# A two-layer Perceiver kernel: the opening of its first stage, the row stores and the expert loop of its last, in another order

### Which function is being tuned?

```
x: (16, 64, 512), ctx: (16, 1601, 512)
# first stage
x1 = layernorm(x)
energy = einsum('bcn,bmn->bcm', x1, ctx); attn = softmax(energy, -1)
attn = attn / (1e-9 + attn.sum(axis=1, keepdims=True))
x_r = einsum('bcm,bmn->bcn', attn, ctx)
t = x1 - (conv_w @ x_r + conv_b);  x = x + x1 + relu(batchnorm(t))
# kept for layer 1: s = K*s + ctx[t], averaged over t (a weighted sum of the context rows)
...
# last stage, 1024 tokens, 8 experts of width 256, two chosen by token
h = layernorm(x); g = softmax(h @ gate_w.T); the two best of g + gate_b
y_e = (silu(h @ W1[e].T) * (h @ W3[e].T)) @ W2[e].T
x = x + shared(h) + sum over the two chosen e of g[e] * y_e
```

### Which lines change?

The constants lose their own block and are made by GpSimd inside the first stage. Two of the eight x tiles are loaded first, then the first context pieces, then the other six tiles; small weights go behind the first pair's context. The scan of powers comes first on VectorE; wcol is made from two small matmuls, one turning and a scan of 12. Only two tiles are normalised ahead of the pairs; each later tile is normalised and turned inside a pair. In the last stage the row stores are issued ahead of the last four experts' weights, the gather of tile i+3 ahead of the scatter of tile i, and shared and routed additions take turns.

```diff
 # first stage, order of TensorE
         for j in range(LEAD):
             yield ("T", 0, j)
+        yield ("N", 0, 0)
...
                 if j == 0:
                     yield ("S", p, 0)
+                    if p + 1 < NP:
+                        yield ("N", p + 1, 0)
...
-            for q in range(2):
-                half = slice(q * NP // 2, (q + 1) * NP // 2)
-                sp.dma_start(g.X[:, half, :], xv[:, half, :]).then_inc(s_x[q], 16)
+            sp.dma_start(g.X[:, 0:FIRST, :], xv[:, 0:FIRST, :]).then_inc(s_x[0], 16)
             for p in range(NP):
                 for c in range(4):
+                    if p == 0 and c == 1:
+                        sp.dma_start(g.X[:, FIRST:NP, :], xv[:, FIRST:NP, :]).then_inc(s_x[1], 16)
...
+            normal(0, range(FIRST))
+            for p in range(FIRST):
+                normalise(p)
+
+            dve.wait_ge(s_wp, 1)
+            nc.vector.tensor_copy(wrev[:, 0:2], out[:, 0:2]).then_inc(s_wc, 1)
+            dve.wait_ge(s_wf, 1)
+            nc.vector.tensor_copy(wcol[:, MF:MT], out[:, 17:18])
+            ch.link(nc.vector.tensor_copy(wk[:, 1, 0:1], out[:, 16:17]))
+            ch.link(nc.vector.tensor_tensor_scan(wcol[:, MF - 1::-1], wk[:, 0, :], wk[:, 1, :], 0.0,
+                                                 ALU.mult, ALU.add))
+            normal(1, range(FIRST, NP))
...
-            for i in range(MT):
-                first, step = (T - 1 + M - 1 - i - MF * (P - 1), MF) if i < MF else (0, 1)
-                last = nc.tensor.matmul(out[:, i:i + 1], wrow[0:1, first:first + step * (P - 1) + 1:step],
+            for n, (first, step) in enumerate(((T - 1 + M - 1 - (MF - 1) - MF * (P - 1), MF), (0, 1))):
+                last = nc.tensor.matmul(out[:, n:n + 1], wrow[0:1, first:first + step * (P - 1) + 1:step],
                                         g.ones[0:1, 0:1], start=True, stop=True)
...
+            def normal_columns(p):
+
+                if p == 0:
+                    pe.wait_ge(s_wc, 1)
+                    nc.tensor.matmul(out[:, 16:18], g.flip[:], wrev[:, 0:2], start=True, stop=True).then_inc(s_wf, 1)
+                pe.wait_ge(s_xn, p + 1)
+                pe.wait_ge(s_tc[0], STEPS * p + (LEAD if p == 0 else 0))
+                for k in range(KC):
+                    last = nc.tensor.transpose(ring[0][:, k * P:(k + 1) * P], xt[:, p, k * P:(k + 1) * P], g.ident[:])
+                last.then_inc(s_xnt, 1)
 # last stage
             sp.dma_start(rt[:], w["route"]).then_inc(s_rt, 16)
-            for e in range(exp.EARLY, NE):
-                exp.load(sp, w, e)
             for p in range(NP):
                 sp.wait_ge(norm.s_xn, p + 1)
...
                 sp.dma_start(exp.xrows[1 + p * P:1 + (p + 1) * P, :], norm.xn[:, p % 4, :]).then_inc(s_kept[p % 4], 16)
+            for e in range(exp.EARLY, NE):
+                exp.load(sp, w, e)
...
             for i in range(NT):
+                if i + 3 < NT:
+                    gather(i + 3)
                 pool.wait_ge(s_yv, i + 1)
                 pool.indirect_dma_start(exp.yrows, bass.IndirectOffsetOnAxis(ap=dst[:, i:i + 1].bitcast(U32), axis=0),
                                         yv[:, i % 2, :], None).then_inc(s_sc[i % 2], 16)
-                if i + 3 < NT:
-                    gather(i + 3)
...
-            add_shared(0)
+            for p in range(4):
+                add_shared(p)
...
             for a in range(NP):
-                if a == NP // 2:
-                    add_shared(1)
-                dve.wait_ge(s_bk[a], 16)
...
+                if a < 4:
+                    add_shared(4 + a)
+                add_routed(a)
```

More of the change, by code:

```diff
@@ L254, in finish @@
         nc.scalar.activation(dst[:, c:c + self.PC], self.piece[:, n % 2, :], ACT.Copy, bias=-ROUND).then_inc(self.s_w, 1)
[L257 to L288, removed]
@@ new lines, in constants @@
+def constants(pool, g, made, used):
+    pool.memset(g.ident[:], 0.0).then_inc(used, 1)
+    pool.memset(g.ones[:], 1.0).then_inc(used, 1)
+    pool.memset(g.flip[:], 0.0).then_inc(used, 1)
+    pool.memset(g.identb[:], 0.0).then_inc(used, 1)
+    pool.memset(g.causal[:], 0.0).then_inc(used, 1)
+    pool.memset(g.halves[:], 0.0).then_inc(used, 1)
+    pool.wait_ge(used, 6)
+    pool.affine_select(out=g.ident[:], in_=g.ident[:], compare_op=ALU.not_equal, fill=1.0, base=0,
+                       pattern=[[-1, P]], channel_multiplier=1).then_inc(made, 1)
+    pool.affine_select(out=g.flip[:], in_=g.flip[:], compare_op=ALU.not_equal, fill=1.0, base=-(P - 1),
+                       pattern=[[1, P]], channel_multiplier=1).then_inc(made, 1)
+    pool.affine_select(out=g.identb[:], in_=g.identb[:], compare_op=ALU.not_equal, fill=1.0, base=0,
+                       pattern=[[-1, P]], channel_multiplier=1).then_inc(made, 1)
+    for n, off in enumerate((-T, 0, T)):
+        pool.affine_select(out=g.halves[:], in_=g.halves[:], compare_op=ALU.not_equal, fill=0.5, base=off,
+                           pattern=[[-1, P]], channel_multiplier=1).then_inc(made, 1)
+        pool.wait_ge(made, 4 + n)
+    for j in range(2):
+        h = g.causal[j * T:(j + 1) * T, :]
+        pool.affine_select(out=h, in_=h, compare_op=ALU.is_ge, fill=NEG, base=0,
+                           pattern=[[-1, T]], channel_multiplier=1).then_inc(made, 1)
+    pool.wait_ge(made, 8)
@@ L321, in phase_a @@
     kk = sb("kk", [P, 2])
+    wk = sb("wk", [P, 2, MF])
+    FIRST = 2
     wrow = E
@@ L330, in phase_a @@
     s_x, s_cw = [sem(f"x{i}") for i in range(2)], sem("weights")
+    s_made, s_used = sem("constants"), sem("constants_zeroed")
     s_ctx = [[sem(f"ctx{s}{c}") for c in range(4)] for s in range(4)]
@@ L334, in phase_a @@
     s_xt, s_wz, s_wr, s_wp, s_wc = (sem(n) for n in ("xt", "wrow_zero", "wrow", "wcol_psum", "wrev"))
-    s_wf, s_w, s_wt = sem("wflip_psum"), sem("wcol"), sem("wtot")
+    s_wf, s_wt = sem("wflip_psum"), sem("wtot")
     s_t = [sem(f"ctT_psum{i}") for i in range(2)]
@@ L388, in _ @@
                             sp.dma_start(ctx[0:ML, b % 4, MF, :], w["ctx"][b, MF * P:M, :]).then_inc(s_ctx[b % 4][3], 16)
+                if p == 0:
+                    sp.wait_ge(s_pch, 1)
+                    for h in range(2):
+                        sp.dma_start(cw[h * T:(h + 1) * T, h * T:(h + 1) * T], w["conv_wT"]).then_inc(s_cw, 16)
+                    for n, src in enumerate((w["conv_b"], w["bn_gamma"], w["bn_beta"])):
+                        for h in range(2):
+                            sp.dma_start(vec[h * T:(h + 1) * T, n:n + 1], src.rearrange("(c o) -> c o", o=1))\
+                                .then_inc(s_cw, 16)
         @block.gpsimd
         def _(pool):
+            pool.memset(wrow[:, 0:T - 1], 0.0).then_inc(s_wz, 1)
             pool.memset(cw[:], 0.0).then_inc(s_pch, 1)
-            pool.memset(wrow[:, 0:T - 1], 0.0).then_inc(s_wz, 1)
             pool.memset(pick[:], 0.0).then_inc(s_pick, 1)
@@ L396, in _ @@
             pool.memset(pick[:, 31:32], 1.0).then_inc(s_pick, 1)
+            constants(pool, g, s_made, s_used)
             for p in range(NP):
@@ L404, in _ @@
             pool.wait_ge(s_xo, NP // 2)
+            pool.wait_ge(s_made, 8)
         @block.vector
@@ L408, in _ @@
             ch = Chain(dve, s_dch)
[L409 to L422, removed]
             dve.wait_ge(s_k, 1)
@@ L427, in _, with normal @@
             dve.wait_ge(s_wz, 1)
+            dve.wait_ge(s_used, 2)
             nc.vector.tensor_tensor_scan(wrow[:, T - 1:], bc(kk[:, 0:1], P, M), bc(g.ones[:, 0:1], P, M), 0.0,
                                          ALU.mult, ALU.add).then_inc(s_wr, 1)
+            nc.vector.memset(wk[:, 0, 0:1], 0.0)
+            nc.vector.tensor_copy(wk[:, 0, 1:MF], bc(kk[:, 0:1], P, MF - 1))
+            nc.vector.memset(wk[:, 1, 1:MF], 1.0)
+            def normal(q, pairs):
+                n = len(pairs)
+                dve.wait_ge(s_x[q], 16)
+                before = sum(2 * k + 1 for k in (FIRST,)[:q])
+                for p in pairs:
+                    nc.vector.bn_stats(st[:, p, :], g.X[:, p, :]).then_inc(s_stat, 1)
+                dve.wait_ge(s_stat, before + n)
+                for p in pairs:
+                    nc.vector.bn_aggr(mv[:, p, :], st[:, p, :]).then_inc(s_stat, 1)
+                dve.wait_ge(s_stat, before + 2 * n)
+                lot = slice(pairs[0], pairs[-1] + 1)
+                nc.vector.tensor_scalar(sd[:, lot], mv[:, lot, 1], LN_EPS, None, ALU.add).then_inc(s_stat, 1)
+                dve.wait_ge(s_sd, q + 1)
+                ch.link(nc.vector.reciprocal(rstd[:, lot], sd[:, lot]))
@@ new lines, in normalise @@
+            def normalise(p):
+                nc.vector.tensor_scalar(xt[:, p, :], g.X[:, p, :], mv[:, p, 0:1], rstd[:, p:p + 1],
+                                        ALU.subtract, ALU.mult).then_inc(s_xn, 1)
+            normal(0, range(FIRST))
[5 more added lines that the diff above has]
+            nc.vector.tensor_copy(wcol[:, MF:MT], out[:, 17:18])
@@ L430, in _ @@
```

(72 more changed lines are left out.)

### What does the profiler show before the change?

How to read it: one execution, slowest core, us unless ns; L and a number is a source line. 1 busy time by engine, 2 the same in 40 slices (tenths; PEclk the granted TensorE clock), 3 DMA queues, 4 the chain that set the end, 5 groups by cost and what they waited for, 6 DMA issues and landing times. The chain is left out here.

```text
span 1274.2 us, 13813 instructions
## 1 busy us (share of the span) xinstructions
PE 1028.1 (81%) x5046; PEld 540.1 (42%) x5061; DVE 662.5 (52%) x1228; ACT 457.2 (36%) x818; POOL 112.1 (9%) x131
## 2 busy tenths in 40 slices
PE   2999999999993799999858765579875687878784
PEld 1654455444532554555513322445543353333333
DVE  5565465546536244345256898399993351111115
ACT  2343333333412756655427873133432111111100
POOL 4000000000002000000000025300000012122110
PEclk9799999999997999999888997589997699888887
DMA  7405333542304102100010000610003302121115
GB/s 285 194 2 207 143 130 141 207 174 105 135 1 200 65 34 99 67 1 1 1 60 1 1 1 0 257 75 1 1 1 126 142 25 66 50 67 57 59 50 206
DMA packets 22611, 109.43 MB, mean 86 GB/s; under 512 B 3937, under 2 KB 4065, under 8 KB 13586
## 3 DMA queue, kind: packets, MB, share of 16 engines
q1 hardware_dynamic: 18082, 96.45, 19.8%
q0 software_dynamic: 3680, 12.06, 2.9%
q10 hardware_dynamic: 784, 0.04, 0.0%
HBM read 98.31 MB, written 10.23 MB: 85 GB/s over the span
## 5 line engine op out<-in xcount | busy, mean ns | idle before, releaser
L578 ACT ACTIVATE a_ctT<-a_ring 128x512 f32<-128x512 f32 (+1 forms) x208 | 109.8, 579 | 163.6 <-PE a_ring L623 151.6
L450 DVE SCALAR_TENSOR_TENSOR a_acc<-a_ctx,a_wcol,a_acc 128x1024 f32<-128x1024 f32 x96 | 123.3, 1284 | 3.4
L623 PEld LDWEIGHTS a_ring<-ident,a_ctx 128*128 128x128 f32 x768 | 83.7, 142 | 76.0 <-issue 42.2
L657 PE MATMUL a_out<-a_ctx,a_a 128*64 128x512 f32 (+1 forms) x416 | 106.5, 607 | 2.7 <-DVE a_a L489 2.7
L623 PE MATMUL a_ring<-ident,a_ctx 128*128 128x128 f32 x768 | 106.7, 283 | 0.6 <-ACT a_ctT L578 0.6
L642 PE MATMUL a_en<-a_ctT,a_xnT 128*64 128x512 f32 (+1 forms) x512 | 105.8, 508 | 0.0
L2127 PE MATMUL f_a<-exp_all,exp_raw 128*128 x184 | 89.6, 611 | 1.7 <-ACT exp_raw L2043 1.7
L827 DVE TENSOR_REDUCE b_nmax<-b_sc 128x1 f32<-128x512 f32 x64 | 41.2, 685 | 66.0 <-PE b_sc L1002 66.0
L1987 DVE COPY f_yv<-f_y 128x512 f32<-128x512 f32 x23 | 15.9, 692 | 94.3 <-PE f_y L2149 94.3
L2149 PE MATMUL f_y<-exp_all,f_place 128*128 x92 | 60.7, 796 | 1.0 <-DVE f_place L1981 1.0
L460 DVE TENSOR_REDUCE a_mxc<-a_en 128x1 f32<-128x512 f32 (+1 forms) x32 | 18.3, 572 | 77.6 <-PE a_en L642 77.6
(11 more groups left out here) (376 smaller groups left out, 1802.5 us busy)
## 6 DMA issues: line engine op xcount, KB each, us to landing
a_ctx<-in_ctx SPq DMA_DIRECT2D x48, 1024.0 KB, 7.0
exp_all<-in_mr SPq DMA_DIRECT2D x8, 1536.0 KB, 16.6
b_tern_raw<-in_f SPq DMA_DIRECT2D x4, 2048.0 KB, 15.7
exp_all<-yrows SPq DMA_DIRECT2D x8, 512.0 KB, 8.4
a_ctx<-in_ctx SPq DMA_DIRECT2D x16, 130.0 KB
X<-in_x SPq DMA_DIRECT2D x2, 1024.0 KB, 8.6
xrows<-exp_raw SPq DMA_DIRECT2D x8, 256.0 KB, 8.9
out<-X SPq DMA_DIRECT2D x8, 256.0 KB, 3.9
```

The source lines that it names most:

```text
L450: ins = nc.vector.scalar_tensor_tensor(acc[rows], src, wcol[rows, i:i + 1], acc[rows], ALU.mult, ALU.add)
L578: nc.scalar.activation(ctT[:, (STEPS * p + j) % 4, h, 0:n], ring[h][:, 0:n], ACT.Copy)\
L623: last = nc.tensor.transpose(ring[h][:, i * P:(i + 1) * P], src[:, 4 * c + i, j % 4 * P:(j % 4 + 1) * P], g.ident[:])
L657: last = nc.tensor.matmul(out[h * T:(h + 1) * T, :], a2[0:rows, p % 2, i, h * T:(h + 1) * T], ctx[0:rows, (2 * p + h) % 4, i, :], start=(i ...
```

### How long did it take before?

| | |
|---|---|
| median of 3 runs | 1275.57 us (1274.5 to 1275.86) |
| profiled execution, its own time | 1275.91 us |
| its span | 1274.2 us |
| PE / DVE / ACT / POOL busy | 81% / 52% / 36% / 9% of the span |
| opening, 0 to 46 us: PE busy, granted clock, DMA | 19.13 us, 0.81, 326 GB/s |
| first pair, 46 to 100 us: PE busy, granted clock | 51.75 of 54 us, 1.00 |
| expert loop, 1040 to 1140 us: PE busy, granted clock | 79.53 of 100 us, 0.90 |
| expert loop, 1140 to 1240 us: PE busy, granted clock | 78.59 of 100 us, 0.88 |
| last 34 us: PE busy, granted clock, DMA | 17.63 us, 0.75, 200 GB/s |

### Did it help?

Faster: a run takes 8.5% less time than it did.

The changed kernel takes 1166.49 us (median of four runs, 1163.55 to 1168.87) against 1275.03 us for the kernel before beside it (1272.88 to 1275.86). The ratio is 0.915 with a 95% interval of 0.9126 to 0.9174, so 108.5 us are gone.

A forecast was written before the change was run, and what follows sets the result against it. Four stretches were each taken to be bound by something other than TensorE's work. Savings of 62 (loop), 18 (opening), 12 (row stores) and 4 us (end) sum to 96, giving 1179 us, range 1166 to 1200.

The forecast's parts named there:

- the loop: Expert loop in the last stage: 20 rounds fall from 9.1 to 6.0 us each, about 62 us saved.
- the opening: Start of the kernel: first energies at about 21 us instead of 46.68; 25 us gained, 7 taken back, 18 left.
- the row stores: Last stage: 16.90 us on the chain behind 6 MB of weights, about 4 alone; 12 us saved.
- the tail: Kernel's end: VectorE's 5.50 us wait for the shared product's second half hides behind DRAM reads; 4 us saved.
- The main cause: Expert loop: gathers issued a round earlier remove TensorE's 20 waits for gathered rows, 40.2 us; at least 40 us saved.
- The clock rises when the wait goes: Expert loop: TensorE's granted clock, 0.88 to 0.90 with waits, rises; if it stays, the time is nearer 1201 us.
- The way to a slower kernel: Eight pairs: turnings make TensorE wait and slow, 13 us a pair or more, about 1284 us; slower: 0.02.

### Why was the prediction right, and where its sum was short?

The forecast was 1179 us (1166 to 1200) and faster with near certainty; measured were 1166.49 us, inside the range by 0.5 us; one of the four executions, at 1163.55, lay below it. The sum of the gains was 96 us, and 108.5 were measured. In the traces (109.3 us) the loop gave 4.3 us more than forecast, the opening 4.2 more, stages hardly changed 4.7 that the sum did not have, the row stores 1.3 more and the tail 1.2 less.

**The main cause, as forecast.** In the kernel before, the gather of a tile's rows was issued behind a scatter that needed the current round's last result, so the loop ran around a ring of TensorE, VectorE, GpSimd and DMA. Issued ahead of the scatter, the gather lands before it is needed. With this order alone put back in the changed kernel, the time rose from 1166.49 to 1232.16 us: 65.7 of the 108.5 us are this one move. The forecast said 62; it took rounds of 6.0 us, and they took 5.81, all of it TensorE's work. The three moves that were put back one at a time (this order, the opening, the row stores) cost 65.7, 24.8 and 14.4 us, 104.9 of the 108.5 together.

**The clock rises when the wait goes: right, and the reason holds.** The forecast went beyond the 40.2 us of idle time because TensorE's granted clock was 0.88 in the loop and 1.00 where it hardly idles. After the change it is 1.00 and the same matmuls take 26.0 us less. The changed kernel with the old gather order shows the reason: its round took 9.27 us at clock 0.87, with an expert's second product at 1.73 us in one round (clock 1.00) and 3.30 in another (clock 0.50). With 1.72 us of useless matmuls put into each wait, the clock was 1.00 and the round 8.15 us, though the gather still set it, and the kernel took 1214.91 us in place of 1232.16. The idle time pulled the clock between its two levels, 2.4 and 1.2 GHz; more work on TensorE raised it. The Trainium skill (TensorE: Matmul & The Clock Gate, section "HAM oscillation — how this bites in real kernels") describes a loop that waits some 3 to 5 us for a DMA at every tile and starts each next tile throttled. This case's traces agree that such a wait costs its idle time and slower matmuls besides (40.2 and 26.0 us); they differ in that waits of about 2 us were enough, and in that only some rounds were slow.

**The opening: right in kind, mis-sized.** The forecast put the first energies at 21 us, a gain of 25, and gave back 7 for the seven later turnings inside the pairs and VectorE's lag: 18 in all. The energies start at 18.02 us, a gain of 28.7, and the pairs give back 6.5: 22.2 by the traces. The return was sized well; the start was not, with TensorE at the context at 11.47 us in place of 41.65. With the whole old first stage put back the kernel took 1191.28 us, 24.8 more; which of its moves gave how much was not run.

**The unchanged stages: a term that was missing.** Between the last energies of the first stage and the start of the last stage the changed kernel took 4.7 us less, with next to no change there. Seven profiles range from 610.9 to 617.6 us there. Whether the earlier opening has a part in it was not settled.

**The row stores: right in size, with one term misread.** The forecast said 12 us for taking the stores out from behind 6 MB of weights: 16.90 us on the chain, less 4 for a store alone. With the stores ahead, though, a store lands in 2.0 us (median) and VectorE waits for none. From the end of the second tile's normalisation to the start of the fifth's it took 17.1 us before and 5.0 after; the 5.0 are work on the tiles between, which ran before too, and the other 12.06 us were VectorE's idle time. So 12 came out, but not because a store alone costs 4. The head of the last stage, up to the first tile's output, is 13.3 us shorter, and with the stores alone put back the kernel took 1180.89 us, 14.4 more. The weights then never made the loop wait.

**The tail: right in kind, smaller.** The forecast was 4 us; the stretch behind the loop is 2.8 us shorter. The forecast took 5.50 us for VectorE's wait for the second half of the shared product; that is how long the chain stands on TensorE, and VectorE idled for 2.42 and 1.87 us of it. After, it idles for 2.16 and 0.46 us, the chain still stands on TensorE there for 4.62 us, and more additions follow it, so the product is hidden only in part. This part was read from the two traces and not run alone.

**The way to a slower kernel did not come.** It was that turnings inside the pairs would make TensorE wait and lower its clock, at 13 us a pair or more. All eight pairs gave back 6.5 us together, and the clock was 1.00 over all of them, from 18 to 336 us.

### What carries over to other kernels?

Where one queue issues both a loop's results and its next inputs, the order in it decides whether the loop overlaps or runs as a ring: read the chain of waits for one round, and issue the input before the instruction that waits for the result. Price a wait of TensorE by more than its idle time when the granted clock of that stretch is below the clock of a dense one; here 40.2 us of waits were worth 66.3 us. A small transfer that a later step needs belongs ahead of a large one that nothing needs yet.

### What did the runs show of the hardware that was not expected?

Waits of about 2 us in rounds of 9 us (20 waits, 41.1 us together, the longest 2.7) were enough to bring the granted clock down to 0.87 on average, with an expert's second product (two multiplications of 512 columns) at 3.30 us in one round and 1.73 in the next. Useless work can pay: 1.72 us of it in each round shortened twenty rounds from 185.36 to 162.90 us, while 3.44 us gave the gain away again (184.87).

A multiplication of 512 float32 columns stands in the trace as two records, one every 0.43 us, so it costs 0.86 us at full clock; one experiment was mis-sized by that factor of two.

The median time of a row store from issue to landing was 8.9 us in the kernel before, with the weights issued ahead of it, and 2.0 us with the stores ahead, for the same 256 KB on the same queue.
